# Spreading the preparation of x over the steps of a graph-attention kernel, with a filled head and one epsilon instruction for two tiles

## The chip, the cores and the metric

One Trainium2 chip, one core of it. The metric is device time of one launch in microseconds (us). The kernel before took 251.49 us (median of three runs, 251.36 to 251.71).

## The reference

x is (8, 1024, 128) f32, adj is (8, 1024, 1024) int32 and holds 0 or 1, and four vectors a_k of 128 numbers score the edges. For every batch the layer builds scores between all pairs of rows of x, keeps those where adj is 1, takes a softmax over each row, multiplies by x, adds x and normalises each row:

```python
def _edge_scores(h, a_k):
    e = jnp.einsum('bid,bjd->bij', h * a_k[:, 0], h)
    return jax.nn.leaky_relu(e, negative_slope=LEAKY_SLOPE)
e_0 = _edge_scores(h, a_0)
...
scores = jnp.where(adj == 1, e_0, NEG_INF)
scores = jnp.where(adj == 2, e_1, scores)
...
alpha = jax.nn.softmax(scores, axis=-1)
return jnp.einsum('bij,bjd->bid', alpha, h)
...
x = _layernorm(x + _L0_gnn_ref(x, adj, L0_gnn_a_0, L0_gnn_a_1, L0_gnn_a_2, L0_gnn_a_3), axis=-1)
```

## The kernel before, in words

A batch is 8 tiles of 128 rows, so there are G = 64 tiles. Each product of f32 numbers is done with two f16 halves, a high part and a rest. One step g of a software pipeline holds work of five tiles, in an order written out by hand for every engine:

- TensorE (PE): `edges(g + 3)`, six matmuls of 512 columns (three products in two halves), needs the merged scores of tile g + 1 gone from its place; `transposes(g + 1)`, eight 128x128 f32 transposes of the probabilities; `gather(g)`, 24 matmuls of some 128 columns into `ps_out`.
- ScalarE (ACT): `slope(g + 3)` (L536), `split_high(g + 1)` (L580), `exponentials(g + 2)` (L558), and from step 7 on `normalise` (L710) of an older tile.
- VectorE (DVE): `split_rest(g)` (L588, two halves), `residual(g - 1)` (L658), `moments(g - 2)` (L669), `eps_parts(g - 1)` (L675), `statistics(g - 1)` (L664), `merge(g + 2)` (L548).
- GpSimd (POOL): `add_mask(g + 3)` (L494) on what slope wrote, `make_mask(g + 5)` (L482) from the loaded adj; at steps 2 and 6 of a batch also a power of 1.02 us (L692), at steps 3 and 7 two short ones.
- SyncE (SP): the DMA queue for adj, x, the outputs and, once per batch, `turn_x`, two transposing DMAs that make `x_pair` for gather.

A batch needs x transposed and split into `hT` (four f16 parts) before its first edges. That preparation works on half batches h (batch h // 2, half h % 2), ahead of the batch. Each half takes: a turn of 32x32 squares on DVE (L389, `x_squares` into `ps_prep`), high on ACT (L401), rest on DVE (L407), scaled on ACT (L414), scaled rest on DVE (L420). All five use the one bank `ps_prep`, so a half starts its turn only after the half before has its scaled rest. `prep_step(h)` gives the step of high; the turn is one step earlier, rest and scaled one step later, scaled rest two later. With PREP = (-3, 1) and counted modulo 8, high stands at steps 5 and 1, scaled at 6 and 2 on ACT; turn at 4 and 0, rest at 6 and 2, scaled rest at 7 and 3 on DVE. For batch 1 the first turn stands in step 0.

The head: PE runs seven matmuls on zeros (`keep_warm`), transposes batch 0's x in two halves as they land, runs seven more on zeros, then edges(0), which waits for `first_tile_ready`, then edges(1), which waits for `hT_ready`.

## Time and profile before

| | us |
|---|---|
| median of three runs | 251.49 |
| the profiled execution | 251.6 |
| its span | 249.8 |
| PE busy | 238.6 (96%) |
| ACT busy | 232.6 (93%) |
| DVE busy | 228.9 (92%) |
| POOL busy | 221.5 (89%) |

The profiled execution's time is 1.8 us above its span. Four engines are busy nearly all the time, so shares alone do not tell which one sets the pace; the period of a step is read from the starts of one kind of instruction in the timeline. Instructions of one engine overlap a little at their ends, so what one costs in a row is the distance to the next start rather than its duration. PE's granted clock reads 1.00 in every stretch up to the last tiles.

### The profile page before, as it was taken

To read this page: it belongs to the slowest core of one execution; us is meant where nothing else is said; L and a number is where in the kernel's file an instruction comes from. 1 tells how busy PE (TensorE), PEld (TensorE's weight loads), DVE (VectorE), ACT (ScalarE), POOL (GpSimd) and SP (SyncE) were. 2 spreads that over 40 slices of the span, in tenths; PEclk is the share of its full clock that TensorE was granted. 3 is DMA by queue.
4 is the path that set the end of the run, shared out by engine and by line. 5 is a ranking of instruction groups with operands and counts; after the bars stand their busy time and mean duration, and the time that the engine had idled before them with its cause. 6 is when DMAs were issued, how large, how long until landed. Compare 5 with 4: busy or idle time off the path is not lost.

```text
span 249.8 us, 6852 instructions
## 1 busy us (share of the span) xinstructions
PE 238.6 (96%) x2464; PEld 182.9 (73%) x2464; DVE 228.9 (92%) x573; ACT 232.6 (93%) x291; POOL 221.5 (89%) x205
## 2 busy tenths in 40 slices
PE   6889999999999999999999999999999999999982
PEld 2357867777877788778777877787786788778781
DVE  0669999999999999999999999999999998898896
ACT  3799989999999999999999999999999999999893
POOL 2949789989999999999999999999999999999723
PEclk9999999999999999999999999999999999999997
DMA  6999899987499956999589984999569444910104
GB/s 186 290 276 291 180 311 333 216 197 228 128 237 218 282 178 206 195 184 343 173 200 238 237 254 142 239 190 284 182 197 247 172 130 169 217 39 1 45 3 127
DMA packets 70834, 49.74 MB, mean 199 GB/s; under 512 B 46096, under 2 KB 62480, under 8 KB 70800
## 3 DMA queue, kind: packets, MB, share of 16 engines
q1 hardware_dynamic: 69984, 48.71, 74.3%
q10 hardware_dynamic: 816, 0.59, 0.8%
q8 instruction: 20, 0.33, 0.5%
q14 instruction: 14, 0.11, 0.2%
HBM read 41.42 MB, written 4.19 MB: 183 GB/s over the span
## 4 chain that ended last, share of the span: by engine, by line
issue 31%; POOL 26%; PE 23%; ACT 10%; DMA 5%; DVE 3%; SPq 1%; POOLq 1%; ACTq 0%
POOL mask L482 13%; POOL sloped L494 9%; PE ps_edge L513 8%; PE ps_trans L571 7%; ACT probs L558 4%; PE ps_out L642 3%; ACT pT_hi L580 3%; PE ps_out L645 3%; PE ps_out L644 3%; DMA adj_in<-in_adj 2%; DMA x_pair<-hT 2%; POOL std_inv L692 2%; ACT sloped L536 1%; ACT y_out L710 1%; DVE neg_scores L548 1%
## 5 line engine op out<-in xcount | busy, mean ns | idle before, releaser
L494 POOL TENSOR_TENSOR sloped<-sloped,mask 128x1024 f32<-128x1024 f32 x60 | 128.1, 2136 | 6.8 <-ACT sloped L536 6.6
L513 PE MATMUL ps_edge<-hT 128*128 128x512 f16 x384 | 93.3, 379 | 0.8 <-DVE row_min L548 0.7
L642 PE MATMUL ps_out<-x_pair,pT_hi 128*128 128x129 f16 x496 | 87.1, 220 | 0.4 <-DMA x_pair<-hT 0.4
L645 PE MATMUL ps_out<-x_pair,pT_lo 128*128 128x129 f16 x496 | 87.0, 220 | 0.0
L644 PE MATMUL ps_out<-x_pair,pT_hi 128*128 128x128 f16 x496 | 87.0, 219 | 0.0
L588 DVE SCALAR_TENSOR_TENSOR pT_lo<-ps_trans,pT_hi 128x512 f16<-128x512 f32 x124 | 79.5, 681 | 5.9 <-ACT pT_hi L580 2.7
L548 DVE CUSTOM_DVE_ANT_0 neg_scores<-ps_edge,sloped 128x1024 f32<-128x1024 f32 x64 | 77.6, 1214 | 3.8 <-ACT sloped L536 2.0
L558 ACT ACTIVATE probs<-neg_scores,row_min 128x1024 f32<-128x1024 f32 x64 | 73.7, 1153 | 0.4 <-DVE row_min L548 0.2
L536 ACT ACTIVATE sloped<-ps_edge 128x1024 f32<-128x1024 f32 x64 | 65.7, 1027 | 6.6 <-PE ps_edge L513 4.0
L571 PEld LDWEIGHTS ps_trans<-ident,probs 128*128 128x128 f32 x496 | 56.0, 141 | 20.1 <-ACT probs L558 12.0
L482 POOL TENSOR_SCALAR mask<-adj_in 128x1024 bf16<-128x1024 int32 x63 | 65.8, 1044 | 3.5 <-DMA adj_in<-in_adj 3.5
L571 PE MATMUL ps_trans<-ident,probs 128*128 128x128 f32 x496 | 65.8, 275 | 2.3 <-ACT probs L558 0.9
L580 ACT ACTIVATE pT_hi<-ps_trans 128x1024 f16<-128x1024 f32 x62 | 63.4, 1023 | 0.9 <-PE ps_trans L571 0.9
L513 PEld LDWEIGHTS ps_edge<-hT 128*128 128x128 f16 x384 | 34.6, 98 | 32.7 <-issue 1.9
L642 PEld LDWEIGHTS ps_out<-x_pair,pT_hi 128*128 128x128 f16 x496 | 48.5, 98 | 1.3 <-DMA x_pair<-hT 0.7
L644 PEld LDWEIGHTS ps_out<-x_pair,pT_hi 128*128 128x128 f16 x496 | 48.5, 98 | 0.6
L645 PEld LDWEIGHTS ps_out<-x_pair,pT_lo 128*128 128x128 f16 x496 | 48.5, 98 | 0.0
L710 ACT ACTIVATE y_out<-y,shift,std_inv 128x128 f32<-128x128 f32 x62 | 29.8, 489 | 0.9 <-DMA out<-y_out 0.9
L658 DVE SCALAR_TENSOR_TENSOR y<-x_raw,ps_out 128x129 f32<-128x129 f32 x62 | 21.3, 344 | 0.0
L692 POOL TENSOR_TENSOR std_inv<-variance,power 128x4 f32<-128x4 f32 (+2 forms) x18 | 17.2, 954 | 4.0 <-DVE variance L683 2.8
L664 DVE BATCH_NORM_STATS2 stats<-y 128x6 f32<-128x128 f32 x64 | 18.3, 287 | 0.0
L389 DVE STREAM_TRANSPOSE ps_prep<-x_squares 128x512 f32<-128x512 f32 x14 | 10.1, 723 | 2.3 <-DMA x_squares<-in_x 2.0
(68 smaller groups left out, 125.3 us busy)
## 6 DMA issues: line engine op xcount, KB each, us to landing
adj_in<-in_adj SPq DMA_DIRECT2D x63, 512.0 KB, 4.2
...
```

The lines of the kernel that those rows point to most:

```text
L482: pool.tensor_scalar(mask[:, g % MASK_SLOTS, :], adj_in[:, g % ADJ_SLOTS, :], -1.0, NO_EDGE, ALU.add, ALU.mult).then_inc(mask_ready, 1)
L494: pool.tensor_tensor(sloped[:, g % 2, c:N], sloped[:, g % 2, c:N], mask[:, g % MASK_SLOTS, c:N], ALU.add).then_inc(masked_ready, 1)
L513: last = pe.matmul(z[:, c:c + BANK], hT[:, b % 2, kind, rows], hT[:, b % 2, m, c:c + BANK], start=start, stop=stop)
L536: act.activation(sloped[:, g % 2, :], ps_edge[:, g % 2, :], ACT.Relu, scale=(1.0 - SLOPE) / SLOPE).then_inc(sloped_ready, 1)
L548: dve.tensor_tensor_reduce(out=neg_scores[:, g % ROW_SLOTS, :], in0=ps_edge[:, g % 2, :], in1=sloped[:, g % 2, :], scale=-1.0 / E_SCALE, s ...
L558: act.activation(probs[:, g % ROW_SLOTS, :], neg_scores[:, g % ROW_SLOTS, :], ACT.Exp, bias=row_min[:, g:g + 1], scale=-1.0).then_inc(prob ...
L571: last = pe.transpose(ps_trans[:, j, :], probs[:, g % ROW_SLOTS, j * P:(j + 1) * P], ident[:, :])
L580: act.activation(pT_hi[:, g % 2, :], ps_trans[:, :, :].rearrange("p t d -> p (t d)"), ACT.Copy, scale=P_SCALE).then_inc(hi_ready, 1)
L588: dve.scalar_tensor_tensor(pT_lo[:, g % 2, half], ps_trans[:, k * Q:(k + 1) * Q, :].rearrange("p t d -> p (t d)"), P_SCALE, pT_hi[:, g % 2 ...
L642: pe.matmul(place[:, 0:D + 1], pT_hi[:, g % 2, pj], x_pair[:, b % 2, j, D:2 * D + 1], start=(j == 0), stop=False)
L644: pe.matmul(place[:, 0:D], pT_hi[:, g % 2, pj], x_pair[:, b % 2, j, 0:D], start=False, stop=False)
L645: last = pe.matmul(place[:, 0:D + 1], pT_lo[:, g % 2, pj], x_pair[:, b % 2, j, D:2 * D + 1], start=False, stop=(j == T - 1))
```

## The change

- Preparation on ACT and DVE gets a table with a step for each of its five parts. Modulo 8: turn 5 and 2, high 6 and 2, rest 7 and 3, scaled 0 and 3, scaled rest 1 and 4.
- Batch 1's x is transposed by PE (four f32 transposes per half, `prepare_transposes`, ahead of edges in steps 0 and 2). Its squares are no longer loaded, and its x is loaded earlier.
- The head: an additional short matmul on zeros, one between the two halves of transposes, six instead of seven behind them, three ahead of edges(2), two in step 0. edges(0) goes bank by bank and starts on `first_rest_ready`; edges(1) to edges(3) wait for `first_rest_ready` 2 in place of `hT_ready`.
- gather writes tiles alternately into the two halves of `ps_out`, and one `eps_pair` does two tiles at even steps. An even tile's gather waits for it, an odd tile's for `y_ready` of the tile before. Tile 61 moves from `ps_prep` to `ps_out`, and so does tile 63.

```diff
-WARM_GAP = 7
+WARM_GAP = 6
...
-PREP_FIRST = (0, 3)
...
-PREP_SECOND = (-2, 1)
-PREP = (-3, 1)
+PREP_FIRST = {"high": (0, 2), "rest": (1, 3), "scaled": (1, 3), "scaled_rest": (2, 4)}
+PREP = {"turn": (-3, 2), "high": (-2, 2), "rest": (-1, 3), "scaled": (0, 3), "scaled_rest": (1, 4)}
...
+PLACE = 256
...
         def load_squares(sp, b):
-            if b >= 3:
-                sp.wait_ge(turned_ready, 2 * (b - 2))
+            if b >= 4:
+                sp.wait_ge(turned_ready, 2 * (b - 3))
...
-        def prep_step(h):
-            b, k = h // 2, h % 2
-            return T * (b - 1) + (PREP_FIRST, PREP_SECOND, PREP)[min(b, 3) - 1][k]
+        def prep_step(stage, h):
+            return T * (h // 2 - 1) + (PREP_FIRST if h < 4 else PREP)[stage][h % 2]
+        def prepare_transposes(pe, h):
+            wait_x(pe, 1)
+            pe.wait_ge(hT_ready, h)
+            for s in range(Q):
+                last = pe.transpose(ps_prep[:, s * P:(s + 1) * P], x_raw[:, 1, Q * (h % 2) + s, 0:D], ident[:, :])
+            last.then_inc(prepT_ready, 1)
...
         def turn_squares(dve, h):
             b, half = h // 2, slice(h % 2 * BANK, (h % 2 + 1) * BANK)
-            dve.wait_ge(squares_loaded[b % 2], 64 * ((b + 1) // 2))
+            dve.wait_ge(squares_loaded[b % 2], 64 * (b // 2))
...
         def prepare_high(act, h):
             b, half = h // 2, slice(h % 2 * BANK, (h % 2 + 1) * BANK)
-            act.wait_ge(turned_ready, h - 1)
+            if b == 1:
+                act.wait_ge(prepT_ready, h + 1)
+            else:
+                act.wait_ge(turned_ready, h - 3)
...
             z = ps_edge[:, g % 2, :]
             if g == 0:
-                pe.wait_ge(first_tile_ready, 1)
+                pe.wait_ge(first_rest_ready, 1)
+            elif g < Q:
+                pe.wait_ge(first_rest_ready, 2)
             else:
                 pe.wait_ge(hT_ready, 2 * b + 2)
...
+            if g == 0:
+                for c in range(0, N, BANK):
+                    if c == BANK:
+                        pe.wait_ge(first_tile_ready, 1)
+                    for kind, m in ((2, 0), (2, 1), (3, 0)):
+                        pe.matmul(z[:, c:c + BANK], hT[:, b % 2, kind, rows], hT[:, b % 2, m, c:c + BANK],
+                                  start=(kind == 2 and m == 0), stop=False)
+                last = mask_part(True)
+                last.then_inc(edges_ready, 1)
+                return
             product(2, 0, True, False)
...
@@ -615,7 +638,8 @@
         def gather_place(g):
-            return ps_prep if g in (G - 3, G - 1) else ps_out
+            half = slice(g % 2 * PLACE, (g % 2 + 1) * PLACE)
+            return ps_prep[:, half] if g == G - 2 else ps_out[:, half]
...
             if g < G - 2:
                 pe.wait_ge(lo_ready, 2 * g + 2)
-            if g >= G - 2:
-                pe.wait_ge(eps_ready, g - 1)
-            elif g >= 1 and g != G - 3:
-                pe.wait_ge(eps_ready, g)
+            if g in range(2, G - 2, 2):
+                pe.wait_ge(eps_ready, g // 2)
+            if g in range(1, G - 2, 2):
+                pe.wait_ge(y_ready, g)
+            if g == G - 1:
+                pe.wait_ge(eps_ready, G // 2 - 1)
...
-        def eps_parts(dve, g):
+        def eps_pair(dve, g):
+            r = g % Y_SLOTS
+            dve.wait_ge(y_ready, g + 2)
+            dve.scalar_tensor_tensor(eps_part[:, r:r + 2], y[:, r:r + 2, D], EPS,
+                                     ps_out[:, :].rearrange("p (k c) -> p k c", c=PLACE)[:, :, D],
+                                     op0=ALU.mult, op1=ALU.mult).then_inc(eps_ready, 1)
...
@@ -731,10 +766,9 @@
             load_first_adj(sp, 1)
             for g in range(1, 4):
                 load_adj(sp, g)
-            load_squares(sp, 1)
+            load_x(sp, 1)
             for g in range(4, ADJ_SLOTS):
                 load_adj(sp, g)
-            load_x(sp, 1)
             load_x(sp, 2)
             for k in range(KINDS):
                 sp.dma_start(a_cols[:, k:k + 1], a_all[k]).then_inc(a_loaded, 16)
...
             keep_warm(WARM_UP)
+            pe.matmul(ps_out[:, 0:2 * P], warm[:, 0:P], warm[:, 0:2 * P], start=True, stop=True)
             pe.wait_ge(ident_ready, 1)
-            for h in range(2):
-                first_transposes(pe, h)
+            first_transposes(pe, 0)
+            keep_warm(1)
+            first_transposes(pe, 1)
             keep_warm(WARM_GAP)
             pe.wait_ge(consts_ready, 1)
             edges(pe, 0)
             edges(pe, 1)
+            keep_warm(3)
             edges(pe, 2)
             transposes(pe, 0)
...
             for g in range(G):
+                for h in (2, 3):
+                    if g == prep_step("high", h):
+                        prepare_transposes(pe, h)
                 if g + 3 < G:
                     edges(pe, g + 3)
+                if g == 0:
+                    keep_warm(2)
...
             for g in range(G):
                 for h in range(2, 2 * B):
-                    if g == prep_step(h):
+                    if g == prep_step("high", h):
                         prepare_high(act, h)
-                    if g == prep_step(h) + 1:
+                    if g == prep_step("scaled", h):
                         prepare_scaled(act, h)
...
             dve.wait_ge(first_high_ready, 3)
-            first_rest(dve, 2, P, BANK)
+            first_rest(dve, 2, P, BANK).then_inc(first_rest_ready, 1)
             dve.wait_ge(first_high_ready, 4)
             first_rest(dve, 2, BANK, N).then_inc(hT_ready, 2)
             merge(dve, 0)
...
                 for h in range(2, 2 * B):
-                    if g == prep_step(h) + 1:
+                    if g == prep_step("rest", h):
                         prepare_rest(dve, h)
-                    if g == prep_step(h) + 2:
+                    if g == prep_step("scaled_rest", h):
                         prepare_scaled_rest(dve, h)
-                    if g == max(0, prep_step(h) - 1):
+                    if h >= 4 and g == prep_step("turn", h):
                         turn_squares(dve, h)
...
                 if g >= 2:
                     moments(dve, g - 2)
                 if g in range(1, G - 1):
-                    eps_parts(dve, g - 1)
+                    if g % 2 == 0:
+                        eps_pair(dve, g - 2)
                     statistics(dve, g - 1)
...
             residual(dve, G - 2)
-            eps_parts(dve, G - 2)
```

PE at its start, before (`ps_prep` and `ps_trans` take the transposed x, `warm` holds zeros, L513 is edges, L521 its mask part):

```order
L376 MATMUL ps_prep<-ident,x_raw 128x128 [waits first_loaded0,ident_ready]
L376 MATMUL ps_prep<-ident,x_raw 128x128 x3
L376 MATMUL ps_trans<-ident,x_raw 128x128 [waits first_loaded1]
L376 MATMUL ps_trans<-ident,x_raw 128x128 x3
L808 MATMUL ps_out<-warm 128x512 x7
L513 MATMUL ps_edge<-hT 128x512 [waits first_tile_ready,consts_ready]
L513 MATMUL ps_edge<-hT 128x512 x5
L521 MATMUL ps_edge<-mask,ident_bf 128x512 [waits mask_ready]
L521 MATMUL ps_edge<-mask,ident_bf 128x512
L513 MATMUL ps_edge<-hT 128x512 [waits hT_ready]
L513 MATMUL ps_edge<-hT 128x512 x5
```

PE at its start, after (L542 is edges(0), L533 its mask part):

```order
L845 MATMUL ps_out<-warm 128x256
L376 MATMUL ps_prep<-ident,x_raw 128x128 [waits first_loaded0,ident_ready]
L376 MATMUL ps_prep<-ident,x_raw 128x128 x3
L842 MATMUL ps_out<-warm 128x512
L376 MATMUL ps_trans<-ident,x_raw 128x128 [waits first_loaded1]
L376 MATMUL ps_trans<-ident,x_raw 128x128 x3
L842 MATMUL ps_out<-warm 128x512 x6
L542 MATMUL ps_edge<-hT 128x512 [waits first_rest_ready,consts_ready]
L542 MATMUL ps_edge<-hT 128x512 x2
L542 MATMUL ps_edge<-hT 128x512 [waits first_tile_ready]
L542 MATMUL ps_edge<-hT 128x512 x2
L533 MATMUL ps_edge<-mask,ident_bf 128x512 [waits mask_ready]
```

One matmul on zeros stands between the two groups of transposes and one fewer behind them; edges(0) has its wait for `first_tile_ready` in the middle.

ACT in batch 1, before: from normalise (L710) of step 12 to slope (L536) of step 15:

```order
L710 ACTIVATE y_out<-y,shift,std_inv 128x128
L401 ACTIVATE hT<-ps_prep 128x512
L536 ACTIVATE sloped<-ps_edge 128x1024
L580 ACTIVATE pT_hi<-ps_trans 128x1024
L558 ACTIVATE probs<-neg_scores,row_min 128x1024
L710 ACTIVATE y_out<-y,shift,std_inv 128x128
L414 ACTIVATE hT<-ps_prep,a_factor 128x512
L536 ACTIVATE sloped<-ps_edge 128x1024
L580 ACTIVATE pT_hi<-ps_trans 128x1024
L558 ACTIVATE probs<-neg_scores,row_min 128x1024
L710 ACTIVATE y_out<-y,shift,std_inv 128x128
L536 ACTIVATE sloped<-ps_edge 128x1024
```

ACT, after: from normalise (L745) of step 13 to slope (L559) of step 16, with high L411 and scaled L424:

```order
L745 ACTIVATE y_out<-y,shift,std_inv 128x128
L411 ACTIVATE hT<-ps_prep 128x512
L559 ACTIVATE sloped<-ps_edge 128x1024
L603 ACTIVATE pT_hi<-ps_trans 128x1024
L581 ACTIVATE probs<-neg_scores,row_min 128x1024
L745 ACTIVATE y_out<-y,shift,std_inv 128x128
L559 ACTIVATE sloped<-ps_edge 128x1024
L603 ACTIVATE pT_hi<-ps_trans 128x1024
L581 ACTIVATE probs<-neg_scores,row_min 128x1024
L745 ACTIVATE y_out<-y,shift,std_inv 128x128
L424 ACTIVATE hT<-ps_prep,a_factor 128x512
L559 ACTIVATE sloped<-ps_edge 128x1024
```

One full step without preparation now lies between high and scaled of the first half; for the second half the two still stand in successive steps.

DVE at the start of step 8, before: scaled rest (L420) and turn (L389) of the next half together, then split rest (L588):

```order
L420 SCALAR_TENSOR_TENSOR hT<-ps_prep,a_factor,hT 128x512 [waits prep_scaled_ready]
L389 STREAM_TRANSPOSE ps_prep<-x_squares 128x512 [waits hT_ready,squares_loaded0]
L588 SCALAR_TENSOR_TENSOR pT_lo<-ps_trans,pT_hi 128x512 [waits hi_ready]
L588 SCALAR_TENSOR_TENSOR pT_lo<-ps_trans,pT_hi 128x512
L658 SCALAR_TENSOR_TENSOR y<-x_raw,ps_out 128x129 [waits pv_ready]
L669 BN_AGGR mean_var<-stats 128x2 [waits stats_ready]
L675 SCALAR_TENSOR_TENSOR eps_part<-y,ps_out 128x1 [waits y_ready]
L664 BN_STATS stats<-y 128x6 [waits y_ready]
L548 ISA neg_scores,row_min<-ps_edge,sloped 128x1024 [waits probs_ready,masked_ready]
```

DVE, after: from step 9, with scaled rest (L430), to the turn (L396) at the start of step 10:

```order
L430 SCALAR_TENSOR_TENSOR hT<-ps_prep,a_factor,hT 128x512 [waits prep_scaled_ready]
L611 SCALAR_TENSOR_TENSOR pT_lo<-ps_trans,pT_hi 128x512 [waits hi_ready]
L611 SCALAR_TENSOR_TENSOR pT_lo<-ps_trans,pT_hi 128x512
L685 SCALAR_TENSOR_TENSOR y<-x_raw,ps_out 128x129 [waits pv_ready,x_loaded1]
L696 BN_AGGR mean_var<-stats 128x2 [waits stats_ready]
L691 BN_STATS stats<-y 128x6 [waits y_ready]
L571 ISA neg_scores,row_min<-ps_edge,sloped 128x1024 [waits probs_ready,masked_ready]
L571 ISA row_min 128x1
L396 STREAM_TRANSPOSE ps_prep<-x_squares 128x512 [waits hT_ready,squares_loaded0]
```

The two are a step apart, and at the odd step the epsilon instruction is gone.

## Rows read from the trace of the kernel before

**Rows 1.** The page's part 1: busy us, share of the span, instructions of each engine.

```profile
PE 238.6 (96%) x2464; PEld 182.9 (73%) x2464; DVE 228.9 (92%) x573; ACT 232.6 (93%) x291; POOL 221.5 (89%) x205
```

**Rows 2.** Timeline, ACT (start, us, engine, line, out<-in, xcount): slope of tiles 3, 11, 19, 51, 59.

```profile
17.80 1.03 ACT L536 ACTIVATE sloped<-ps_edge 128x1024 f32<-128x1024 f32 x1
...
47.18 1.02 ACT L536 ACTIVATE sloped<-ps_edge 128x1024 f32<-128x1024 f32 x1 [0.17 <-PE ps_edge L513]
...
76.65 1.03 ACT L536 ACTIVATE sloped<-ps_edge 128x1024 f32<-128x1024 f32 x1 [0.17 <-PE ps_edge L513]
...
192.28 1.02 ACT L536 ACTIVATE sloped<-ps_edge 128x1024 f32<-128x1024 f32 x1 [0.16 <-PE ps_edge L513]
...
221.16 1.03 ACT L536 ACTIVATE sloped<-ps_edge 128x1024 f32<-128x1024 f32 x1
```

**Rows 3.** Timeline, ACT: three steps in row, the first two with preparation.

```profile
152.33 0.57 ACT L401 ACTIVATE hT<-ps_prep 128x512 f16<-128x512 f32 x1
152.81 1.01 ACT L536 ACTIVATE sloped<-ps_edge 128x1024 f32<-128x1024 f32 x1
...
156.04 0.68 ACT L414 ACTIVATE hT<-ps_prep,a_factor 128x512 f16<-128x512 f32 x1
156.61 1.03 ACT L536 ACTIVATE sloped<-ps_edge 128x1024 f32<-128x1024 f32 x1
...
159.84 1.04 ACT L536 ACTIVATE sloped<-ps_edge 128x1024 f32<-128x1024 f32 x1
```

**Rows 4.** The chain that ended last (start, us, what): two steps without preparation.

```profile
209.23 1.29 PE ps_edge L513 x6
...
212.75 1.29 PE ps_edge L513 x6
```

**Rows 5.** Timeline, weight loads (PEld): transposes that wait for the exponential.

```profile
145.22 0.86 PEld L571 LDWEIGHTS ps_trans<-ident,probs 128*128 128x128 f32 x8 [0.57 <-ACT probs L558]
```

**Rows 6.** Timeline, POOL: mask addition at both ends of four steps without preparation.

```profile
208.62 2.14 POOL L494 TENSOR_TENSOR sloped<-sloped,mask 128x1024 f32<-128x1024 f32 x1
...
222.84 2.13 POOL L494 TENSOR_TENSOR sloped<-sloped,mask 128x1024 f32<-128x1024 f32 x1
```

**Rows 7.** Timeline, DVE: preparation and what follows it.

```profile
153.96 0.69 DVE L407 SCALAR_TENSOR_TENSOR hT<-ps_prep,hT 128x512 f16<-128x512 f32 x1
154.76 1.29 DVE L588 SCALAR_TENSOR_TENSOR pT_lo<-ps_trans,pT_hi 128x512 f16<-128x512 f32 x2
...
157.75 0.74 DVE L420 SCALAR_TENSOR_TENSOR hT<-ps_prep,a_factor,hT 128x512 f16<-128x512 f32 x1
158.58 1.29 DVE L588 SCALAR_TENSOR_TENSOR pT_lo<-ps_trans,pT_hi 128x512 f16<-128x512 f32 x2
...
160.17 0.16 DVE L675 SCALAR_TENSOR_TENSOR eps_part<-y,ps_out 128x1 f32<-128x1 f32 x1
160.24 0.29 DVE L664 BATCH_NORM_STATS2 stats<-y 128x6 f32<-128x128 f32 x1
...
161.60 0.72 DVE L389 STREAM_TRANSPOSE ps_prep<-x_squares 128x512 f32<-128x512 f32 x1
162.24 1.26 DVE L588 SCALAR_TENSOR_TENSOR pT_lo<-ps_trans,pT_hi 128x512 f16<-128x512 f32 x2
```

**Rows 8.** Timeline, PE and DVE: fill; keep-warm matmuls, first scores, first turn of x.

```profile
6.51 1.67 PE L808 MATMUL ps_out<-warm 128*128 128x512 bf16 x7
8.18 1.45 PE L513 MATMUL ps_edge<-hT 128*128 128x512 f16 x6
...
16.09 0.73 DVE L389 STREAM_TRANSPOSE ps_prep<-x_squares 128x512 f32<-128x512 f32 x1 [1.97 <-DMA x_squares<-in_x]
```

**Rows 9.** Timeline, PE and DVE: gather of tile 48 after its transfer, and of tile 61.

```profile
193.55 0.23 PE L642 MATMUL ps_out<-x_pair,pT_hi 128*128 128x129 f16 x1 [0.44 <-DMA x_pair<-hT]
...
239.59 0.35 DVE L658 SCALAR_TENSOR_TENSOR y<-x_raw,ps_out 128x129 f32<-128x129 f32 x1
...
239.76 0.22 PE L642 MATMUL ps_prep<-x_pair,pT_hi 128*128 128x129 f16 x1
```

6 lines of the change are left out of this document (4 added, 2 removed).

## Prediction

> **What bounds the kernel now.** I read the busy shares first [rows 1]: PE 96%, ACT 93%, DVE 92%, POOL 89%. Four engines so full mean that the pace is set by how their small delays meet, so the next view is the timeline, for the distance between equal instructions of successive steps. Slope of tile 3 starts at 17.80, of tile 11 at 47.18, of 19 at 76.65, of 51 at 192.28, of 59 at 221.16 [rows 2]. So the first batch of steps takes 29.38 us, the second 29.47, the next four 115.63 (28.91 each), the one after 28.88. Before 17.80 lies the fill, after 221.16 the last steps and the tail.
>
> Where no preparation is done, a step takes 212.75 - 209.23 = 3.52 us, with edges, transposes and gather back to back on PE [rows 4]: 8 x 3.52 = 28.16 is PE's floor for a batch, so a middle batch loses 0.75. The other engines' floors, from starts to next starts:
> - ACT: a plain step is 159.84 - 156.61 = 3.23; high adds 152.81 - 152.33 = 0.48, scaled 156.61 - 156.04 = 0.57 [rows 3]. A batch: 8 x 3.23 + 2 x 1.05 = 27.94. But a step with one of them is 3.71 or 3.80, above 3.52, and two stand in succession: 0.47 late. PE then stands before its transposes, as its weight loads do for 0.57 at 145.22 [rows 5].
> - DVE: split rest to the next preparation is 161.60 - 158.58 = 3.02 or 157.75 - 154.76 = 2.99, say 3.00 a step; rest adds 154.76 - 153.96 = 0.80, scaled rest 158.58 - 157.75 = 0.83, turn 162.24 - 161.60 = 0.64 [rows 7]. A batch: 24.0 + 2 x 2.27 = 28.54. That is above PE's floor.
> - POOL: four steps without any preparation elsewhere take 222.84 - 208.62 = 14.22 with its power in them [rows 6], so 28.44 a batch.
>
> So no engine can give much: the batch of 28.9 stands 0.4 above the highest floor, and what can be won is in the ordering.
>
> **The change, part by part.**
>
> *Spread on ACT.* High at step 6 and scaled at step 0 now have a plain step on each side. A single one is 0.19 or 0.28 late against 3.52, and the plain step behind it wins 0.29 back. High at 2 and scaled at 3 stay in succession: 0.47 late once a batch, in place of twice. If PE's loss of 0.75 a batch comes half from each pair (0.37), one half goes and some 0.05 comes back from the single late steps: -0.3 a batch.
>
> *Spread on DVE, and one epsilon for two tiles.* Epsilon costs 160.24 - 160.17 = 0.07 of issue [rows 7], not its duration of 0.16; half of them go, 4 x 0.07 = 0.28 a batch. DVE's floor falls to 28.26, under POOL's 28.44. But turn, rest and scaled rest now stand at steps 1 to 5 without a plain step between: 3.83, 3.64, 3.80, 3.83, 3.64, less 0.07 at the even ones. Against 3.52 that is 1.0 late by step 5, and steps 6 and 0 (2.93 each) win it back. How late DVE may be before gather waits no row shows directly. From below: none, if split rest is always needed at once. From above: 0.71, which rest, scaled rest and turn in the successive steps 6, 7 and 0 made before (3.80 + 3.83 + 3.64 - 3 x 3.52), in batches that ran at 28.9. Between them I take about 0.6: after ACT's pair has put PE 0.35 back, DVE's 1.0 is 0.65 relative to it, so DVE adds about 0.05. ACT's pair and DVE's run fall on the same steps, so their losses overlap and do not add.
>
> A middle batch is then 28.16 + 0.35 + 0.05 = 28.56, which is also 0.12 above POOL's floor. I take 28.55: -0.36 for each of the four (28.91), -1.4 together. The batch that ends at 221.16 has preparation in its first half only and a wait for a transfer, below: 28.88 to 28.6, -0.3.
>
> *The second batch of steps* took 29.47, 0.56 more than the middle ones, since scaled rest and turn stood together at step 8 (1.47 on DVE ahead of split rest). They are now in steps 9 and 10: 28.65, -0.8.
>
> *The first batch, x by PE.* Two turns (1.28 on DVE, with the stack in step 2) go; PE gets eight transposes. Four take about half of an eight-transpose block, which fills PE between edges and gather; 3.52 less 1.29 for edges [rows 4] leaves 2.23 for eight transposes and 24 short matmuls, so at most 0.55 and at least 0.3 for four. The first four fall in step 0, where PE waits for the exponential and ACT is the bound: nothing. The second four, at step 2, also wait for scaled rest of the half before; I take 0.55 on the path. Without the stack I put the batch at 28.4: PE's floor and half of what a middle batch will lose, since ACT has no normalise in the first seven steps. With 0.55 that is 28.95, -0.4; the bounds are 28.16 + 0.3 = 28.5 and the old 29.4.
>
> *The head.* Seven matmuls on zeros took 1.67 behind the transposes and edges(0) started at 8.18 [rows 8]; six take 0.24 less, and edges(0) no longer waits for the second bank. edges(1) no longer waits for the last part of hT and follows at once. ACT and PE then run 0.25 ahead up to slope of tile 3. The turn at 16.09, which waited 1.97 for the squares, goes from before split rest of tile 0; ACT is the bound there, so that gives nothing more: -0.25. The additional matmuls on zeros fall in PE's waits: nothing, or +0.2 if one of them is caught behind a wait that ends early. The squares' transfer goes from SP's early queue; the x that takes its place is needed only at step 0.
>
> *turn_x.* Scaled rest of the second half moves from step 3 to 4, but turn_x stands in SP's queue behind an adj load that waits for a mask made at step 5, and edges need hT at step 5 too. So it costs nothing. The transfer was late for gather once: at 193.55, PE 0.44 [rows 9]. I leave that wait.
>
> *Tail.* Gather of tile 61 started at 239.76 in a bank of its own. Now it waits for residual of tile 60, which ran from 239.59 to 239.94 [rows 9]. That is 239.94 - 239.76 = 0.18 later and the time of a signal: +0.2, on the path, as the last tiles' work on PE follows.
>
> **Sum**, against the profiled execution of 251.6 (span 249.8, 1.8 around it): -0.25 - 0.4 - 0.8 - 1.4 - 0.3 + 0.2 = -2.95, so 248.65. The median of the runs is 0.1 below the profiled one: 248.5.
>
> [...]
>
> **Rivals.**
> - *Only POOL's floor is left.* ACT's and DVE's lateness both vanish behind POOL's. Batches 2 to 7 take 28.44 each: 170.64 in place of 173.98, -3.34, with -0.25, -0.4 and +0.2: -3.8, so 247.7. For it: 14.22 for four steps is above PE's 14.08, so POOL is the engine that falls behind where nothing else does [rows 6]. Against: ACT's pair at 2 and 3 remains.
> - *The run of five on DVE.* If PE allows DVE less than about 0.2, the 1.0 of steps 1 to 5 is paid whole: 28.16 + 0.95 = 29.1 a batch. First batch 29.4, second 29.3, four at 29.1, the next 28.8: 203.9 against 203.36, +0.5, with -0.25 and +0.2, so slower, 252.0. For it: DVE 92% busy and five loaded steps where there were three at most. Against: the 0.71 of three loaded steps before, in a batch that lost only 0.75 in all.
> - *The transfer of x_pair becomes the wait.* A faster batch leaves it less time, while its issue stays with the mask of step 5. If gather waits 0.5 in five more batches: +2.5, so 251.0. For it: the wait at 193.55. Against: the distance from that mask to gather is three steps, and these hold less preparation than before but not less than 3 x 3.52.
> - *Half of it.* The lateness of 2 and 3 is what cost all along and the single steps cost nothing either way: batches stay at 28.8, only the head, the stacks and the first batch give: 250.0.
>
> **Chances.** Forecast 0.56, POOL's floor 0.2, half 0.1, the transfer 0.06, DVE's run 0.08. The likeliest one's own range is 247.9 to 249.4; the range for 8 in 10 is 247.0 to 250.6. Under about 0.2% (0.5 us) a change of this kernel cannot be told from none. Faster by more: 0.87; within: 0.04; slower: 0.09.
>
> **What would show it.** Right: slopes of tiles 19 to 51 at 28.5 to 28.6 a batch, slope of tile 3 near 17.5, the waits of weight loads for the exponential only about step 4 of a batch, DVE idle at steps 6 and 0. POOL's floor: POOL without a wait for sloped and batches at 28.44. DVE's run: PE's gather or transposes waiting for pT_lo at steps 3 to 5. Transfer: waits for x_pair at tiles 8, 16, 24 and so on. The forecast is wrong at its root if PE's step without preparation is not 3.52.

## The result, and the profile of the changed kernel

The changed kernel takes 250.0 us (median of 8 runs, 249.1 to 250.8) where the kernel before took 251.56 beside it: ratio 0.9936, 95% interval 0.9912 to 0.9959. It was forecast at 248.5, in a range of 247.0 to 250.6. It is faster, as was forecast, and the time lies in the range, but the gain is about half of the 3.0 us of the sum, and 250.0 lies outside the likeliest case's own range of 247.9 to 249.4. The profiled execution is one of the shorter runs: 249.2 us, span 247.4, against 251.6 and 249.8, so a gain of 2.4 between the two profiled executions. All figures by stage below are of profiled executions.

The time misses the forecast by 1.5 us, and only 0.55 of that is in the stages: the profiled execution was forecast at 248.65 and took 249.2. The other 0.9 is the step from there to the median, put at 0.1 below the profiled execution and measured 0.8 above it. The eight runs lie in two groups, four at 249.1 to 249.6 and four at 250.4 to 250.8, and the median falls between them; the kernel before had all of its eight at 251.3 to 252.0 here, but beside the kernels below 15 of its 58 at 252.9 to 254.6.

The page of the changed kernel, parts 1 (busy us, share of the span, instructions) and 4 (the chain that ended last, by engine), and then part 4 of the kernel before:

```profile
PE 239.8 (97%) x2478; PEld 185.4 (75%) x2478; DVE 224.9 (91%) x540; ACT 231.6 (94%) x291; POOL 221.5 (90%) x205
...
issue 46%; POOL 46%; DMA 3%; DVE 2%; PE 1%; POOLq 1%; SPq 1%; ACT 0%
```
```profile
issue 31%; POOL 26%; PE 23%; ACT 10%; DMA 5%; DVE 3%; SPq 1%; POOLq 1%; ACTq 0%
```

Against [rows 1], DVE lost 33 instructions and 4.0 us, and POOL has the same busy time as before. The changed kernel's chain runs almost wholly through POOL and issue, the time in which the engine waited for nothing that the profile shows. Shares of busy time would have pointed at PE or ACT. The chain is a hint and no proof; one of the kernels below shows why.

The timeline of ACT, slope of tiles 3, 11, 19, 51 and 59, which answers to [rows 2] (start, us, engine, line, out<-in):

```profile
17.43 1.03 ACT L559 ACTIVATE sloped<-ps_edge 128x1024 f32<-128x1024 f32 x1
...
46.69 1.01 ACT L559 ACTIVATE sloped<-ps_edge 128x1024 f32<-128x1024 f32 x1
...
75.43 1.01 ACT L559 ACTIVATE sloped<-ps_edge 128x1024 f32<-128x1024 f32 x1
...
190.46 1.01 ACT L559 ACTIVATE sloped<-ps_edge 128x1024 f32<-128x1024 f32 x1
...
218.72 1.03 ACT L559 ACTIVATE sloped<-ps_edge 128x1024 f32<-128x1024 f32 x1
```

The differences between those starts, beside those of [rows 2], give the account:

| term | before | after | change | forecast |
|---|---|---|---|---|
| up to slope of tile 3 | 17.80 | 17.43 | -0.37 | -0.25 |
| first batch of steps | 29.38 | 29.26 | -0.12 | -0.4 |
| second | 29.47 | 28.74 | -0.73 | -0.8 |
| the four middle ones | 115.63 | 115.03 | -0.60 | -1.4 |
| the one after | 28.88 | 28.26 | -0.62 | -0.3 |
| from slope of tile 59 to the end of the span | 28.64 | 28.68 | +0.04 | +0.2 |

Two terms are short: the middle batches by 0.8, the first by 0.3. The one after them gave 0.3 more. The excess of the one and the lack of the other have one source: in the changed kernel an insertion stands right in front of slope of tiles 11 to 51, and none in front of slope of tile 59. Timeline of ACT:

```profile
189.89 0.67 ACT L424 ACTIVATE hT<-ps_prep,a_factor 128x512 f16<-128x512 f32 x1
190.46 1.01 ACT L559 ACTIVATE sloped<-ps_edge 128x1024 f32<-128x1024 f32 x1
...
218.14 0.48 ACT L745 ACTIVATE y_out<-y,shift,std_inv 128x128 f32<-128x128 f32 x1
218.72 1.03 ACT L559 ACTIVATE sloped<-ps_edge 128x1024 f32<-128x1024 f32 x1
```

So the mark at tile 11 is read about 0.4 later than without it, and the mark at tile 59 is not; the first batch looks longer by that and the one after the middle shorter. Taken together the two gave -0.74, where -0.7 was forecast. The batches between have the insertion in front at both ends, and their lengths are not touched by it.

The waits of the middle stretch, first of the kernel before (76.6 to 192.3) and then of the changed one (75.4 to 190.5), show what happened on POOL (engine, line, waited for: us in total, times, longest us):

```profile
PEld ps_trans L571 <- ACT probs L558: 7.1, 16, 0.6
ACT sloped L536 <- PE ps_edge L513: 1.5, 9, 0.2
POOL sloped L494 <- ACT sloped L536: 1.5, 8, 0.2
```
```profile
PEld ps_trans L594 <- ACT probs L581: 5.3, 18, 0.5
DVE neg_scores L571 <- POOL sloped L504: 1.5, 4, 0.5
PEld ps_out L669 <- DMA x_pair<-hT: 0.7, 2, 0.4
...
POOL sloped L504 <- ACT sloped L559: 0.5, 3, 0.2
```

POOL waited for slope twice a batch, and now waits about once. DVE, for which the view lists no wait for POOL in this stretch before, now waits for it once a batch. And gather now waits for x_pair, which in this stretch it did not do before. The weight loads' waits for the exponential were to be left only about step 4 of a batch; there are 18 of them in four batches, where there were 16.

### The profile page after: what moved, and what is told of

It is laid out like the page before. It is cut to its first block, busy times and chain, and to the rows that moved or that the text cites. A ratio compares the mean times of both kernels' runs of the same rounds, so it can differ in the third digit from the quotient of the medians.

```text
span 247.4 us, 6843 instructions
## 1 busy us (share of the span) xinstructions
PE 239.8 (97%) x2478; PEld 185.4 (75%) x2478; DVE 224.9 (91%) x540; ACT 231.6 (94%) x291; POOL 221.5 (90%) x205
## 4 chain that ended last, share of the span: by engine, by line
issue 46%; POOL 46%; DMA 3%; DVE 2%; PE 1%; POOLq 1%; SPq 1%; ACT 0%
POOL mask L492 24%; POOL sloped L504 16%; DMA adj_in<-in_adj 3%; POOL std_inv L727 2%; POOL neg_mean L732 1%; POOL variance L718 1%; POOL x_pair L464 1%; POOL shift L735 1%; DVE pT_lo L636 0%; DVE pT_lo L611 0%; DVE neg_scores L571 0%; POOLq L52 0%; PE ps_out L669 0%; ACT pT_hi L630 0%; POOLq L503 0%
## 5 line engine op out<-in xcount | busy, mean ns | idle before, releaser
L525 PE MATMUL ps_edge<-hT 128*128 128x512 f16 x378 | 91.8, 379 | 0.2
L669 PE MATMUL ps_out<-x_pair,pT_hi 128*128 128x129 f16 x504 | 88.5, 220 | 0.5 <-DVE y L685 0.2
L672 PE MATMUL ps_out<-x_pair,pT_lo 128*128 128x129 f16 x504 | 88.5, 220 | 0.0
L671 PE MATMUL ps_out<-x_pair,pT_hi 128*128 128x128 f16 x504 | 88.4, 219 | 0.0
L559 ACT ACTIVATE sloped<-ps_edge 128x1024 f32<-128x1024 f32 x64 | 65.7, 1026 | 6.4 <-PE ps_edge L525 4.0
L594 PEld LDWEIGHTS ps_trans<-ident,probs 128*128 128x128 f32 x496 | 56.6, 141 | 15.6 <-ACT probs L581 8.1
L594 PE MATMUL ps_trans<-ident,probs 128*128 128x128 f32 x496 | 65.1, 274 | 0.2
L669 PEld LDWEIGHTS ps_out<-x_pair,pT_hi 128*128 128x128 f16 x504 | 49.3, 98 | 1.8 <-DMA x_pair<-hT 1.0
L671 PEld LDWEIGHTS ps_out<-x_pair,pT_hi 128*128 128x128 f16 x504 | 49.3, 98 | 0.6
L672 PEld LDWEIGHTS ps_out<-x_pair,pT_lo 128*128 128x128 f16 x504 | 49.3, 98 | 0.0
L745 ACT ACTIVATE y_out<-y,shift,std_inv 128x128 f32<-128x128 f32 x62 | 29.9, 491 | 0.8 <-DMA out<-y_out 0.8
L696 DVE BATCH_NORM_AGGREGATE mean_var<-stats 128x2 f32<-128x6 f32 x64 | 11.0, 172 | 0.0
```

What stands on the lines that cost most here:

```text
L525: last = pe.matmul(z[:, c:c + BANK], hT[:, b % 2, kind, rows], hT[:, b % 2, m, c:c + BANK], start=start, stop=stop)
L559: act.activation(sloped[:, g % 2, :], ps_edge[:, g % 2, :], ACT.Relu, scale=(1.0 - SLOPE) / SLOPE).then_inc(sloped_ready, 1)
L594: last = pe.transpose(ps_trans[:, j, :], probs[:, g % ROW_SLOTS, j * P:(j + 1) * P], ident[:, :])
L669: pe.matmul(place[:, 0:D + 1], pT_hi[:, g % 2, pj], x_pair[:, b % 2, j, D:2 * D + 1], start=(j == 0), stop=False)
L671: pe.matmul(place[:, 0:D], pT_hi[:, g % 2, pj], x_pair[:, b % 2, j, 0:D], start=False, stop=False)
L672: last = pe.matmul(place[:, 0:D + 1], pT_lo[:, g % 2, pj], x_pair[:, b % 2, j, D:2 * D + 1], start=False, stop=(j == T - 1))
```

## Experiments

"Ratio" is to the kernel before, run beside each, with its 95% interval. The kernel before had medians of 251.79, 251.71 and 251.91 us beside the first four, the next four and the last three of these kernels, so a difference of a few tenths between medians of two such groups is not settled by them.

**The changed kernel once more.** No edit; beside other kernels, to see how its times lie.

> The changed kernel, run again beside the three that follow. Its eight runs so far lie in two groups, 249.1 to 249.6 and 250.4 to 250.8 us. Theory (the pair on ScalarE at steps 2 and 3, plus the transfer of x_pair that comes late for gather in some batches): a median of 249 to 251, and a profile in which each middle batch takes 28.6 plus 0.1 to 0.4 where gather waits for x_pair. Rival (POOL's floor 28.44 and something in the data path of adj): batches vary without a wait for x_pair.

Measured: 249.84 (9 runs: six at 249.3 to 249.95, three at 250.9 to 251.1), ratio 0.9922 (0.9889 to 0.9955). The stages repeat: batches 29.29, 28.72, 28.67, 28.80, 28.89, 28.77, 28.27. So do the waits for x_pair, at tiles 8, 24 and 40; the timeline of the weight loads:

```profile
47.19 0.10 PEld L669 LDWEIGHTS ps_out<-x_pair,pT_hi 128*128 128x128 f16 x1 [0.35 <-DMA x_pair<-hT]
...
104.66 0.10 PEld L669 LDWEIGHTS ps_out<-x_pair,pT_hi 128*128 128x128 f16 x1 [0.41 <-DMA x_pair<-hT]
...
162.29 0.10 PEld L669 LDWEIGHTS ps_out<-x_pair,pT_hi 128*128 128x128 f16 x1 [0.35 <-DMA x_pair<-hT]
```

**turn_x ahead of the adj load.** It takes the issue of x_pair out from behind a load that waits for a mask of POOL.

```diff
             for g in range(ADJ_SLOTS, G):
-                load_adj(sp, g)
                 if g % T == 0 and g // T - 1 in range(1, B - 1):
                     turn_x(sp, g // T - 1)
+                load_adj(sp, g)
```

> turn_x stands one adj load earlier in SP's queue, so that it is issued about one step (3.5 us) sooner. Theory that the late transfer costs the remaining 0.1 to 0.3 a batch and makes the runs differ: no wait of gather for x_pair, middle batches at 28.63 each, runs within 0.3 us of each other, time 248.3 to 248.8. Rival (the spread comes from elsewhere): waits gone but the same spread and a median within 0.3 of the kernel run beside it.

Measured: 249.34 (6 runs, 249.07 to 249.75), ratio 0.9881 (0.9844 to 0.9918). SyncE's queue in the changed kernel and then in this one (start, us, operation):

```profile
40.03 0.33 SPq L333 DMA_DIRECT2D adj_in<-in_adj  x1
40.40 3.17 SPq L474 DMA_TRANSPOSE x_pair<-hT  x2
```
```profile
36.93 0.33 SPq L333 DMA_DIRECT2D adj_in<-in_adj  x1
37.30 3.31 SPq L474 DMA_TRANSPOSE x_pair<-hT  x2
```

The transfer is issued 3.1 us earlier, and no wait for x_pair is left. That wait was the change's own new cost. What it is worth depends on where one looks: in the profile the four middle batches go from 115.03 to 114.91 and the second from 28.74 to 28.64, 0.2 together; the medians differ by 0.5 to 0.7, since none of the six runs fell in an upper group. The intervals of the two ratios overlap, so 0.5 is the reading of the medians and not a settled size. I kept this edit in all that follows but one.

**Preparation in other steps.** The table with high at steps 5 and 1, a plain step on either side of each of ACT's insertions, first with the old place of turn_x and then with the new one.

```diff
-PREP = {"turn": (-3, 2), "high": (-2, 2), "rest": (-1, 3), "scaled": (0, 3), "scaled_rest": (1, 4)}
+PREP = {"turn": (-3, 1), "high": (-3, 1), "rest": (-2, 2), "scaled": (-1, 3), "scaled_rest": (0, 4)}
```

> Another table for half batches from 4 on: high at steps 5 and 1, scaled at 7 and 3, so no two preparations follow each other on ScalarE; turn at 5 and 1, rest at 6 and 2, scaled rest at 0 and 4 on VectorE, so that at most three loaded steps follow each other. Theory (the pair at 2 and 3 costs 0.40 a batch): pairs of slopes at 7.05 and batches at 28.3 to 28.45 where no transfer waits, 1.0 to 1.7 us less than the changed kernel. Rival (POOL or the transfer holds the batch where it is): batches stay at 28.6 to 28.8 and the time within 0.4.

> Both edits. Theory: batches at POOL's 28.44 at best, since no other engine's floor is above it, so 247.2 to 247.9. If the two causes are one (a batch made shorter runs into the transfer), the two edits together give more than the sum of each alone.

Measured: 251.11 (12 runs), ratio 0.9959 (0.9936 to 0.9983); with the new place 250.75 (12 runs), 0.9942 (0.9918 to 0.9966). Without the new place one batch took 30.07, with a wait of 1.50 for x_pair at 164.64. With it there is no such wait, and the batches still take 28.98, 0.34 more than the 28.64 of the kernel above. Both were expected to be faster, the second at 247.2 to 247.9, and both are slower than the changed kernel. The theory that breaking the pair of insertions on ACT gains by itself fell: there is no pair here, and the batch is as slow as in the kernel before. The timeline of POOL in this kernel shows what replaces it (with the power of the normalisation between two mask additions):

```profile
76.93 2.14 POOL L504 TENSOR_TENSOR sloped<-sloped,mask 128x1024 f32<-128x1024 f32 x1
80.31 2.15 POOL L504 TENSOR_TENSOR sloped<-sloped,mask 128x1024 f32<-128x1024 f32 x1 [0.23 <-ACT sloped L559]
83.71 1.02 POOL L727 TENSOR_TENSOR std_inv<-variance,power 128x4 f32<-128x4 f32 x1
84.70 2.13 POOL L504 TENSOR_TENSOR sloped<-sloped,mask 128x1024 f32<-128x1024 f32 x1
```

From one mask addition to the next POOL's steps have a pattern of four: about 3.1, then 4.4 with the power in it, 3.6 and 3.1. The high of steps 5 and 1 makes slope late exactly for the mask addition before the power, when POOL has caught up and has to wait. In the other three steps POOL is itself behind, and a late slope costs nothing. In the kernel with the early turn_x the one wait that is left is also the one before the power, in step 5 of the batch, and slope has itself waited for edges there. Timelines of ACT and POOL of that kernel:

```profile
93.45 1.03 ACT L559 ACTIVATE sloped<-ps_edge 128x1024 f32<-128x1024 f32 x1 [0.19 <-PE ps_edge L525]
...
94.56 2.14 POOL L504 TENSOR_TENSOR sloped<-sloped,mask 128x1024 f32<-128x1024 f32 x1 [0.18 <-ACT sloped L559]
```

That those edges are late because of the pair at steps 2 and 3 fits the order of the steps, but is not shown by itself.

**ACT's work in the steps where POOL is behind.** By this reading ACT's insertions belong in the steps in which POOL is behind, and the kernel should then fall to POOL's pace. High stands at steps 6 and 2, scaled at 0 and 4; since scaled of the second half now ends later, edges of the first four tiles of a batch wait only for what they read (scaled rest of the first half, rest of the second), and turn_x waits for rest. On DVE turn and scaled rest move a step as well.

```diff
-PREP = {"turn": (-3, 2), "high": (-2, 2), "rest": (-1, 3), "scaled": (0, 3), "scaled_rest": (1, 4)}
+PREP = {"turn": (-2, 2), "high": (-2, 2), "rest": (-1, 3), "scaled": (0, 4), "scaled_rest": (1, 5)}
 ...
-            sp.wait_ge(hT_ready, 2 * b + 2)
+            sp.wait_ge(prep_rest_ready, 2 * b)
 ...
+            elif b >= 1 and t < Q:
+                pe.wait_ge(hT_ready, 2 * b + 1)
+                pe.wait_ge(prep_rest_ready, 2 * b)
```

> On the kernel with the earlier turn_x: high at steps 6 and 2, scaled at 0 and 4, so both halves have the pattern that cost nothing between steps 6 and 1. On VectorE turn at 6 and 2, rest 7 and 3, scaled rest 1 and 5. The edges of a batch's first four tiles wait only for what they read (scaled rest of the first half, rest of the second), and turn_x for rest. Theory, as it stands after the alternate table: POOL is the bound, and lateness on ScalarE is free in steps where POOL is itself late from its power (modulo 4: 2, 3 and 0) and is paid in step 1: POOL then never waits, batches at 28.44 in place of 28.64, time 1.0 to 1.4 us under the kernel with the earlier turn_x. Rival (the pair on ScalarE is no loss, the 0.2 is from VectorE's order): batches stay at 28.6.

Measured: 248.34 (4 runs, 248.29 to 248.80), ratio 0.9877 (0.9862 to 0.9893). The batches: 29.31, 28.50, 28.46, 28.47, 28.71, 28.63, 28.13. POOL's timeline over four steps:

```profile
76.66 2.14 POOL L504 TENSOR_TENSOR sloped<-sloped,mask 128x1024 f32<-128x1024 f32 x1
79.79 2.13 POOL L504 TENSOR_TENSOR sloped<-sloped,mask 128x1024 f32<-128x1024 f32 x1
83.18 1.02 POOL L730 TENSOR_TENSOR std_inv<-variance,power 128x4 f32<-128x4 f32 x1
84.17 2.13 POOL L504 TENSOR_TENSOR sloped<-sloped,mask 128x1024 f32<-128x1024 f32 x1
...
90.88 2.14 POOL L504 TENSOR_TENSOR sloped<-sloped,mask 128x1024 f32<-128x1024 f32 x1
```

90.88 - 76.66 = 14.22, the pace of the four steps without preparation in [rows 6], and no mask addition of the middle stretch waits for slope. Together with the next one this is the shortest complete kernel of the case. The edit moves steps of ACT and DVE and relaxes two waits at once, so which of these ended POOL's wait is not separated; that the wait ended and the stretch fell to POOL's pace is measured.

**The PE transposes of batch 1 behind edges.** In the first batch the second step takes 4.30, because the second block of transposes stands ahead of edges and waits for scaled rest on DVE. Here edges go first.

```diff
             for g in range(G):
+                if g + 3 < G:
+                    edges(pe, g + 3)
                 for h in (2, 3):
                     if g == prep_step("high", h):
                         prepare_transposes(pe, h)
-                if g + 3 < G:
-                    edges(pe, g + 3)
```

> As the run before, and the four transposes of batch 1's x in steps 0 and 2 stand behind edges on PE. The first batch's second step took 4.30 in place of 3.52. Theory: 0.44 are the transposes, 0.3 their wait for scaled rest ahead of edges; behind edges the wait is over: 3.9 to 4.0, 0.3 less in the first batch. Rival (the slope of that step waits for ScalarE's high, which now waits for later transposes): the step stays at 4.3 or gets longer, and the time is the same or more.

Measured: 248.28 (4 runs), ratio 0.9869 (0.9854 to 0.9884), the same time. The second step becomes 4.45 and the two behind it 3.42 and 3.38; the first batch is 29.23 in place of 29.31. The expected 0.3 did not come. The step itself grew by 0.15, and the two behind it won 0.24 back, so the batch gained 0.08.

**Parts of the change taken back, one at a time.** Each on top of the kernel with the early turn_x (249.34).

Old steps for batch 2 and later, with the step later of batch 2 that the kernel before had:

```diff
-PREP = {"turn": (-3, 2), "high": (-2, 2), "rest": (-1, 3), "scaled": (0, 3), "scaled_rest": (1, 4)}
+PREP = {"turn": (-4, 0), "high": (-3, 1), "rest": (-2, 2), "scaled": (-2, 2), "scaled_rest": (-1, 3)}
 ...
-            return T * (h // 2 - 1) + (PREP_FIRST if h < 4 else PREP)[stage][h % 2]
+            return T * (h // 2 - 1) + (PREP_FIRST if h < 4 else PREP)[stage][h % 2] + (1 if h == 4 else 0)
```

> The kernel with the earlier turn_x, with the old steps for all half batches from 4 on (high 5 and 1, scaled 6 and 2, turn 4 and 0, rest 6 and 2, scaled rest 7 and 3), everything else of the change kept. Theory that the table brings the gain of the middle batches: back to 28.85, about 1.3 to 2 us more than with the new table. Rival (the epsilon pair brings it): 28.64 stays.

Measured: 251.19 (11 runs, 251.0 to 251.6), ratio 0.9969 (0.9945 to 0.9994). So the table is worth 1.85 by the medians and 2.0 by the profiled stages. The batches: 28.89, 29.82, then 28.9 to 29.1, 28.58. Against the kernel with the early turn_x the second batch loses 1.18, the four middle ones 115.79 - 114.91 = 0.88, the last 0.32, and the first wins 0.38. The waits of the middle stretch are those of the kernel before again:

```profile
POOL sloped L504 <- ACT sloped L559: 1.4, 8, 0.2
```

The epsilon of each tile by itself, with its old places:

```diff
-                    if g % 2 == 0:
-                        eps_pair(dve, g - 2)
+                    eps_parts(dve, g - 1)
 ...
-            return ps_prep[:, half] if g == G - 2 else ps_out[:, half]
+            return ps_prep if g in (G - 3, G - 1) else ps_out
```

> The kernel with the earlier turn_x, with one epsilon instruction a tile and the old places of gather's output. Theory (epsilon only frees VectorE, which is not the bound): batches within 0.1 of 28.64, so at most 0.5 in all, and the tail 0.2 less because tile 61's gather waits for nothing. Rival (VectorE's run of five loaded steps is bearable only with the time that the pair frees): batches 0.1 to 0.3 longer, 1 us or more in all.

Measured: 249.60 (5 runs, 249.5 to 249.9), ratio 0.9924 (0.991 to 0.9938): 0.26 longer. The four middle batches take 190.67 - 75.53 = 115.14, 0.23 more. The 0.28 of DVE work saved a batch bought 0.06. The 0.2 that the tail was expected to give back did not show: from slope of tile 59 to the end of the span takes 28.78, against 28.68 with the pair. This kernel's chain, page part 4, is worth a look:

```profile
PE 89%; ACT 4%; DVE 3%; issue 1%; POOL 1%; POOLq 0%; another core or an unknown queue 0%; ACTq 0%
```

The kernel with the early turn_x has POOL 47% and issue 46% in that place. The two are 0.26 apart in time, POOL's power stands in both, and POOL waits for slope 0.9 in one and 0.8 in the other. So the chain alone can name another engine for nearly the same timing.

The head:

```diff
-WARM_GAP = 6
+WARM_GAP = 7
 ...
             if g == 0:
-                pe.wait_ge(first_rest_ready, 1)
-            elif g < Q:
-                pe.wait_ge(first_rest_ready, 2)
+                pe.wait_ge(first_tile_ready, 1)
```
(and without the split edges(0) and the additional matmuls on zeros)

> The kernel with the earlier turn_x, with the head as before: seven matmuls on zeros behind the transposes and no others, edges(0) after first_tile_ready, edges(1) to edges(3) after hT_ready. Theory: slope of tile 3 is 0.3 to 0.4 later, and the time 0.3 to 0.5 more, since nothing behind the head gives it back. Rival (ScalarE is the bound in the head and takes the start back, or the head's gain lies within the scatter): less than 0.15.

Measured: 249.65 (12 runs), ratio 0.9932 (0.9901 to 0.9963). Slope of tile 3 starts at 17.76. But the kernels that share the new head start it anywhere from 17.35 to 17.98, so one profile doesn't tell the two heads apart; by the medians the head is worth 0.3, within the spread. Seven runs lie at 249.55 to 249.65 and five at 251.2 to 251.7: two groups again, in a kernel whose profile has no wait for x_pair. So that wait is not what makes the upper group.

Batch 1 by squares and DVE as before:

```diff
-PREP_FIRST = {"high": (0, 2), "rest": (1, 3), "scaled": (1, 3), "scaled_rest": (2, 4)}
+PREP_FIRST = {"turn": (0, 2), "high": (0, 3), "rest": (1, 4), "scaled": (1, 4), "scaled_rest": (2, 5)}
```
(with load_squares(sp, 1) in place of the early load_x, and no prepare_transposes)

> The kernel with the earlier turn_x, with batch 1's x loaded as squares and turned by VectorE in steps 0 and 2 again, high of the second half at step 3, scaled rest at 5, in place of PE's eight transposes. Theory: PE's transposes cost 0.44 and their wait for scaled rest 0.3 in step 2; the stack on VectorE in step 2 costs 0.5 to 0.6 as before. So within 0.3 either way. Rival (the transposes by PE are a clear gain in the first steps): 0.5 us or more slower without them.

Measured: 249.73 (6 runs, 249.4 to 250.0), ratio 0.9903 (0.9866 to 0.9941): 0.39 longer, where 0.3 either way was expected. First and second batch 29.81 + 28.55 = 58.36 against 57.91. So PE's transposes are worth some 0.4, at the edge of what these medians can tell.

**POOL's power as a multiplication.** If POOL is the bound, taking work from POOL alone must shorten the batch. The power of the normalisation is then left out, so the kernel computes something else.

```diff
-            pool.tensor_tensor(std_inv[:, rows], variance[:, g:g + count], power[:, 0:count], ALU.pow).then_inc(std_ready, 1)
+            pool.tensor_tensor(std_inv[:, rows], variance[:, g:g + count], power[:, 0:count], ALU.mult).then_inc(std_ready, 1)
```

> The kernel with the table of period 4, where POOL's power of -0.5 (1.02 us, once in four steps) is a multiplication; the normalisation is then left out of the computation in that sense, the output is another. Theory (POOL is the bound of the middle batches): POOL falls to some 27.9 a batch, and PE's 28.16 or a bit more becomes the period: 28.2 to 28.3 in place of 28.46, 1.0 to 1.6 us less in all. Rival (28.46 is set by ScalarE's and VectorE's meeting and POOL only looks full): batches stay at 28.4 to 28.5, and POOL shows idle time.

Measured: 246.51 (6 runs, 246.2 to 246.9), ratio 0.9774 (0.9736 to 0.9811), against 248.34 for the same kernel with the power. Page parts 1 and 4, and POOL's waits of the middle stretch:

```profile
PE 238.2 (97%) x2478; PEld 186.2 (76%) x2478; DVE 223.6 (91%) x540; ACT 230.5 (94%) x291; POOL 208.9 (85%) x205
...
PE 91%; DVE 4%; ACT 3%; issue 1%; ACTq 0%
```
```profile
POOL sloped L504 <- ACT sloped L562: 3.8, 9, 0.6
```

POOL now waits, and the time falls by 1.83, a little more than the 1.0 to 1.6 expected; the profiled spans differ by 1.7, of which 0.84 is in the four middle batches and 0.54 behind slope of tile 59. The middle batches go from 28.57 to 28.36 on average: only 0.2, while POOL lost 1.45 of work a batch. Something else stands close behind POOL. The chain names PE, whose equal period gives 28.16, but weight loads still wait for the exponential 16 times, 4.4 in all, and ACT is busy 113.36 of the 113.43 (below), so whether PE or ACT holds this kernel is not shown.

## Why the prediction was right, and where it was not

One view puts the middle stretch of the kernels side by side: windows from slope of tile 19 to slope of tile 51 (us, then busy us and instructions of PE, PEld, DVE, ACT and POOL, the granted clock, DMA share, GB/s). In this order: before, changed, early turn_x, the table of period four, the last without power, and the alternate table with the early turn_x.

```profile
76.65:192.28 115.63, 114.95 (x1218) 89.55 (x1217) 113.04 (x282) 114.11 (x145) 112.17 (x97) 1.00 0.87 220
```
```profile
75.43:190.46 115.03, 114.58 (x1218) 89.85 (x1217) 111.73 (x265) 114.12 (x146) 112.17 (x97) 1.00 0.84 222
```
```profile
75.75:190.66 114.91, 114.65 (x1219) 89.66 (x1217) 111.64 (x265) 114.17 (x145) 112.12 (x97) 1.00 0.90 222
```
```profile
75.46:189.73 114.27, 114.15 (x1218) 89.71 (x1217) 111.21 (x265) 114.16 (x145) 112.08 (x97) 1.00 0.85 223
```
```profile
75.26:188.69 113.43, 113.43 (x1218) 90.32 (x1217) 111.06 (x265) 113.36 (x145) 106.28 (x97) 1.00 0.86 226
```
```profile
75.25:191.38 116.13, 115.81 (x1218) 89.14 (x1217) 111.15 (x265) 115.47 (x146) 112.38 (x97) 1.00 0.87 219
```

In the first four POOL's work is the same, 112.1, and most of the difference in length is what POOL waited.

- **The four middle batches: the mis-sized term.** The forecast of -0.36 a batch measured -0.15. The step that failed is "If PE's loss of 0.75 a batch comes half from each pair (0.37), one half goes": it priced the spread on PE's account. That account does not follow the lengths: weight loads waited for the exponential 7.1, 5.3 and 6.2 in the first three stretches, and the third is the shortest. The account that holds is POOL's. Four times POOL's 28.44 is 113.76. The kernel before stood above it by 1.87, of which POOL's waits for slope are 1.5 [the waits above]; with the early turn_x it stands 1.15 above, and these waits are 0.8 (the line below). So the lengths differ by 0.72 and POOL's waits by 0.7. The spread removed one of two waits of 0.19 a batch, not a loss of 0.37. The table of period four removed the other, and the length fell by another 0.64. The alternate table checks it from the other side: 116.13 is 2.37 above, with 1.8 of waits. What is left above POOL's figure and its waits is 0.35 to 0.6 in these four, and stays open (below). The forecast of 28.55 was lower than this kernel could go with one such wait left (28.44 + 0.19 = 28.63; the batches without a disturbance take 28.64). I had seen that POOL stood only 0.12 below my figure, and treated it as a floor that does not add to what others lose. It does add: the stretches grew by about what POOL waited. POOL's waits of the middle stretch with the early turn_x:

```profile
POOL sloped L504 <- ACT sloped L559: 0.8, 4, 0.3
```

  The changed kernel itself lists 0.5 there and is still 0.12 longer. Part of that is a delay too short for the list, where gather of tile 24 waits for x_pair: that step of POOL is 3.30 and with the early turn_x 3.13.
- **The step to the median: -0.1 forecast, +0.8 measured.** It is the largest single miss, and it has no mechanism behind it on either side. That the median lies in the range of 247.0 to 250.6 is no proof of the stages: with other shares of the two groups it could have come out anywhere from 249.2 to 250.6.
- **The rival "Half of it" (250.0)** hit the time and, with 28.8, nearly the middle batch, which measured 28.76 on average against 28.55 forecast and 28.5 to 28.6 named as the sign of being right. Its mechanism does not hold: it put the whole cost at steps 2 and 3, but the table removed one of POOL's two waits a batch while these steps kept their pair. It also had no upper group in its 250.0; in its own terms it would be compared with the profiled 249.2. So its hit is luck.
- **POOL's floor, the first rival (247.7),** had the right engine and left out that slope still comes late once a batch. The period-four table is that rival made true, at 248.3. The reason is in [rows 6] together with the pattern of four steps; in which step POOL waited could have been read before, since the kernel before shows it eight times in the middle stretch.
- **turn_x: "So it costs nothing ... I leave that wait."** This missed. The wait at tile 48 [rows 9] went, and three of 0.3 to 0.4 came, at tiles 8, 24 and 40. The transfer's issue stays tied to the mask of step 5, while gather comes sooner. The rival on this transfer had the right mechanism and too high a price: 0.2 in the profile, 0.5 by the medians, not 2.5.
- **The first batch: -0.12 for -0.4.** Its second step takes 4.30. ACT's slope of tile 5 waits for edges that stand behind the transposes, and these wait for scaled rest. Timelines of DVE, PE and ACT of the changed kernel:

```profile
22.33 0.75 DVE L430 SCALAR_TENSOR_TENSOR hT<-ps_prep,a_factor,hT 128x512 f16<-128x512 f32 x1
...
23.23 0.63 PE L388 MATMUL ps_prep<-ident,x_raw 128*128 128x128 f32 x4
23.69 1.46 PE L525 MATMUL ps_edge<-hT 128*128 128x512 f16 x6
...
25.19 1.03 ACT L559 ACTIVATE sloped<-ps_edge 128x1024 f32<-128x1024 f32 x1 [0.70 <-PE ps_edge L525]
```

  That step costs 4.30 - 3.52 = 0.78 where I had 0.55; the transposes themselves hold PE for 23.69 - 23.23 = 0.46. The other part is the last step of the batch, 3.90 with the new table's scaled of batch 2 in it, 0.38 above 3.52; that is the insertion in front of the mark at tile 11, and its counterpart is the batch that ends at tile 59. The 0.24 that I had allowed on top of PE's 28.16 covered some of the two. With the old table no insertion stands in front of that mark, and the batch reads 28.89; by POOL's mask additions the two take the same (below).
- **The second batch: -0.73 for -0.8.** With the old table, stack of step 8 and all, the loss is back (29.82). The run brings back the whole table, not the stack alone.
- **The batch after: -0.62 for -0.3.** With the old table it takes 28.58, and with the new one 28.26, so 0.32 of it goes with the table, as forecast in size. But this is the insertion in front of tile 51 and not of tile 59, and no saved time: between POOL's mask additions of the same two tiles the kernel with the old table takes 28.67 and the changed one 28.65. (In the first batch it is the same the other way round: 28.89 and 29.26 by slopes, 29.44 and 29.43 by mask additions.) The kernel before takes 28.99 by mask additions, so what was saved, 0.3, lies between the kernel before and the old table with an early turn_x and one epsilon for two tiles: it fits the wait for x_pair at 193.55, which I had left in, and 0.06 to 0.1 with the epsilon; the two were not taken apart.
- **DVE's run of five.** No cost of it shows: the view lists no weight load that waits for pT_lo in the middle stretch, and DVE itself waits. The 0.05 that I gave it cannot be told from nothing. That half the epsilons are worth 0.28 of DVE work a batch was right, but DVE is not the bound, and the runs show 0.06 a batch.
- **Head and tail.** -0.37 for -0.25, within the scatter of the head's start. Gather of tile 61 waited 0.17 for its residual, as forecast; the end of the span shows 0.04 of it, and taking the pair back gave nothing there (28.78).

The Trainium skill (Perfetto Trace Analysis, section Identifying the Most-Contended Engine) says that TensorE's matmul busy share is not a good measure of how close it is to roofline, and names MFU (the share of the peak arithmetic rate that is used) and the weight-load share in its place. On the busy share this case's rows agree: about the same 1218 matmuls are busy 115.81 of 116.13 with the alternate table, where POOL waits and the batch is 28.98 or more, and 113.43 of 113.43 in the fastest kernel, so PE's row is full in both and grows with the length of the stretch. The weight-load share, 75% of the span in the changed kernel and 76% without POOL's power, does not separate the kernels either. That 28.16 is a true floor of PE is therefore not shown; what is shown is that with POOL's power gone the middle batch fell to 28.36 and not further.

**What stays open.** What sets the upper group of runs, 1.2 to 2 us above the lower: it is there with and without waits for x_pair and in the kernel before, and the profiled executions of these kernels were of the lower group. One middle batch, from tile 35 to 43, takes about 0.2 more in every kernel in which POOL is the bound, with a start of POOL that is 0.18 or 0.19 late for issue, and with the new tables the batch from tile 43 to 51 takes 0.1 to 0.2 more; the cause of neither was tried.
